# Moving the later rotations, the Newton steps and the first normalised h to GpSimd, and splitting the first store and stack, in an attention block

## The edit

- The sine parts of the rotation of batch 1, which VectorE did, and of batches 2 and 3 are made by GpSimd, as tensor_tensor with a broadcast column; their buffer moves from the scores' to V's memory.
- 1/sqrt of the variances: ScalarE takes exp(-0.5 ln v) instead of a square root, and a Newton step on GpSimd (batches 1 to 3, and the second norm's batches 0 to 2) or VectorE (the rest) follows. Table loads are issued by hand, earlier.
- VectorE's statistics of batches 2 and 3 and ScalarE's last masks, roots and first hats move between the units of batch 0.
- The stores for the first stack leave part by part as each is made; the first stack has two heads instead of one; three of the five first bias chunks are loaded behind these transfers instead of before.
- h of batch 0 is made by GpSimd during the last batch and transposed before the last unit; VectorE, not ScalarE, copies its transpose.
- The tiny additions (pool_spare) go; in batches 1 and 2 GpSimd adds all masks of blocks 3 and 4, where TensorE did a quarter.
- Fewer idle products (KEEP_ON) on TensorE; the embedding's products of batches 2 and 3 take their places. The output is stored tile by tile.

```diff
-KEEP_ON = [14, 10, 5, 8]
+KEEP_ON = [8, 3, 3, 5]
+HAT_AT, MASKS_AT = [2, 3, 4, 5], 7
+STAT_AT = [[9, 11], [25, 27]]
+ROOT_AT, STEP_AT, SCALES_AT = [15, 30], [4, 12], 2
+EMBED_ORDER = [0, 2, 3, 1]
+ROOT2_AT, STEP2_AT = 27, 11
-POOL_MASKS = 3 * HALVES
+POOL_ALONE = [[], [3, 4], [3, 4], []]
-        rotation = scores[:, 0:NT, :].rearrange("p c k -> p (c k)").rearrange("p (b t d) -> p b t d", b=2, t=NT)
+        rotation = V[:, :, :, :].rearrange("p k h w -> p (k h w)").rearrange("p (b t d) -> p b t d", b=2, t=NT)
-            return j == ON_PE or (b == 0 and blk < FIRST_ON_PE)
+            return j == ON_PE and blk not in POOL_ALONE[b] or (b == 0 and blk < FIRST_ON_PE)
...
-                    eng.dma_start(dst[:, 0, 0:1, :], term_rows[m, 0:16].rearrange("(h d) s n -> (d s) h n", h=1)).then_inc(stacked_soon, 16)
+                    eng.dma_start(dst[:, 0, 0:2, :], term_rows[m, 0:32].rearrange("(h d) s n -> (d s) h n", h=2)).then_inc(stacked_soon, 16)
...
-        def store_half(eng, side, half, done):
-            eng.wait_ge(rest2, side + 1)
-            eng.wait_ge(cast2, side + 1)
+        def store_half(eng, half, done):
             r = 64 * half
...
+            for stage, made in enumerate((cast1, cast2, rest2)):
+                for of, part, lo, hi, step in STORES:
+                    if part == stage:
+                        eng.wait_ge(made, of + 1)
...
+            load_mask(0, 1, 0)
             load_mask(1, B, 1)
-            for c in range(RING):
+            for c in range(2):
                 load_bias(0, c, first=True)
-            for side in range(2):
-                store_half(sp, side, 0, stored_first)
+            store_half(sp, 0, stored_first)
             stack(sp, 0, 0, first=True)
-            for side in range(2):
-                store_half(sp, side, 1, stored[0])
+            load_bias(0, 2, first=True)
+            store_half(sp, 1, stored[0])
+            load_bias(0, 3, first=True)
             stack(sp, 0, 1, first=True)
             store_parts(sp, 0, 1)
+            load_bias(0, 4, first=True)
...
-                pool.tensor_tensor(pool_spare[:, 2 * slot + h:2 * slot + h + 1], eps[:, :], eps[:, :], ALU.add)
...
-                pool.tensor_scalar(dst[:, :, to], src[:, :, fro], by[:, at + b:at + b + 1], None, ALU.mult).then_inc(sin_part, 1)
+                pool.tensor_tensor(dst, src, by[:, at + b:at + b + 1].broadcast_to([P, D]), ALU.mult).then_inc(sin_part, 1)
...
+            def low_means(b):
+                lo, hi = NT * b, NT * b + NT
+                rest = root_rest[:, lo:hi]
+                newton_root(rstd[:, lo:hi], sd[:, lo:hi], meanvar[:, lo:hi, 1], rest, b + 1)
+                pool.tensor_scalar(rest, meanvar[:, lo:hi, 0], -1.0, None, ALU.mult).then_inc(newton_step, 1)
...
+            def first_h():
+                last = TILES - NT
+                newton_root(rstd2[:, 0:last], sd2[:, 0:last], meanvar2[:, 0:last, 1], root_rest[:, 0:last], B + 1)
+                pool.wait_ge(v_moved, B)
+                pool.tensor_tensor(h_now, X[:, 0:NT, :], meanvar2[:, 0:NT, 0:1].broadcast_to([P, NT, D]), ALU.subtract).then_inc(h_centred, 1)
...
             pool.wait_ge(minus_done, 3)
-            for b in range(2, B):
-                pool.wait_ge(x_in[b], 16)
-                for i in range(4):
-                    turn_sine(b, i)
             pool.wait_ge(w_split, 3)
+            for b in (1, 2):
+                turn_sines(b)
+                rotate(b)
+            turn_sines(3)
+            low_means(1)
+            rotate(3)
...
+                    if first and u == ACT_LAG:
+                        act.wait_ge(sin_part, 4 * (B - 1))
...
+                    if first and u in HAT_AT:
+                        hat(NT + HAT_AT.index(u))
...
             copy_probs(B - 1, UNITS - 3)
-            deviations2(0, TILES - NT)
             copy_probs(B - 1, UNITS - 1)
+            act.preload_act_table(ACT.Gelu_apprx_sigmoid)
             copy_back(B - 1, 0)
             copy_ctx(B - 1, HALVES - 1)
-            copy_hT(0, first=True)
...
             turn(B - 1, UNITS - 2)
+            ctx_turn(B - 1, HALVES - 2)
+            pe.wait_ge(summed, B * UNITS + FREE_S)
+            turn_h(0, first=True)
             turn(B - 1, UNITS - 1)
-            ctx_turn(B - 1, HALVES - 2)
             back_turn(B - 1, 0)
             pv(B - 1, HALVES - 1)
-            turn_h(0, first=True)
+            project_out(B - 1, 0)
             ctx_turn(B - 1, HALVES - 1)
-            project_out(B - 1, 0)
...
-            sines(1)
-            first_rest(0, SIDES[0], bank_e[0])
-            statistics(1)
-            for n, m in enumerate(SIDES):
-                if n + 1 < NT:
-                    first_rest(n + 1, SIDES[n + 1], bank_e[n + 1])
-                second_rest(dve, n, m)
+            row_scales(2)
+            row_scales(3)
+            for pair_of in range(2):
+                for n in (2 * pair_of, 2 * pair_of + 1):
+                    first_rest(n, SIDES[n], bank_e[n])
+                for n in (2 * pair_of, 2 * pair_of + 1):
+                    second_rest(dve, n, SIDES[n])
             for h in range(NV):
                 v_bias(0, h, bank_t[h])
...
+            statistics(1)
```

More of the change, by code:

```diff
@@ L239, in rotate_then_attend_then_feed_forward @@
         stacked = [sem(f"stacked{i}") for i in range(2)]
-        out_in = [sem(f"out_in{i}") for i in range(2)]
+        out_in = [sem(f"out_in{t}") for t in range(NT)]
         ready = sem("ready")
@@ L344, in on_pe @@
             blk, j, q = unit(u)
-            return j == ON_PE or (b == 0 and blk < FIRST_ON_PE)
+            return j == ON_PE and blk not in POOL_ALONE[b] or (b == 0 and blk < FIRST_ON_PE)
         def pool_masks(b, u):
-            blk, j, q = unit(u)
-            return b * POOL_MASKS + 3 * blk + j + 1 - (j > ON_PE) - 3 * FIRST_ON_PE
+            through = b * UNITS + u // 2 * 2
+            return sum(not on_pe(at // UNITS, at % UNITS) for at in range(0, through + 1, 2))
         def by_dve(u):
@@ L406, in stored_before @@
             return b * (16 * len(STORES))
-        def store_half(eng, side, half, done):
-            eng.wait_ge(rest2, side + 1)
-            eng.wait_ge(cast2, side + 1)
+        def store_half(eng, half, done):
             r = 64 * half
[L413 to L417, removed]
+            for stage, made in enumerate((cast1, cast2, rest2)):
+                for of, part, lo, hi, step in STORES:
+                    if part == stage:
+                        eng.wait_ge(made, of + 1)
+                        n = (hi - lo) // step + 1
+                        eng.dma_start(term_rows[2 * of, r:r + 64, lo:hi + 1:step, :],
+                                      parts[r:r + 64, part, 2 * of:2 * of + 1, :].broadcast_to([64, n, S])).then_inc(done, 16)
         def store_parts(eng, b, i):
@@ L521, in _ @@
             with sp.Fori(0, B) as b:
[L522 to L527, removed]
+                for t in range(NT):
+                    sp.wait_ge(o_done, b * NT + t + 1)
+                    dst = out[bass.ds(b, 1), P * t:P * t + P, :].rearrange("o p d -> p (o d)")
+                    sp.dma_start(dst, o_sb[:, t, :]).then_inc(out_in[t], 16)
+            for t in range(NT):
+                sp.wait_ge(out_in[t], 16 * B)
         @block.gpsimd
@@ L574, in rotate, with turn_sines @@
+                pool.tensor_tensor(dst, src, by[:, at + b:at + b + 1].broadcast_to([P, D]), ALU.mult).then_inc(sin_part, 1)
+            def turn_sines(b):
+                pool.wait_ge(x_in[b], 16)
+                if b > 2:
+                    pool.wait_ge(pool_rotated, NT * (b - 2))
+                for i in range(4):
+                    turn_sine(b, i)
             def rotate(b):
                 pool.wait_ge(cos_part, 2 * b + 2)
-                pool.wait_ge(sin_part, 4 * (b - 1))
-                dst = X[:, NT * b:NT * b + NT, :]
@@ L579, in rotate, with newton_root, done @@
-                pool.tensor_tensor(dst, dst, rotation[:, b - 2, :, :], ALU.add).then_inc(pool_rotated, 1)
+                pool.wait_ge(sin_part, 4 * b)
+                for t in range(NT):
+                    dst = X[:, NT * b + t, :]
+                    pool.tensor_tensor(dst, dst, rotation[:, (b - 1) % 2, t, :], ALU.add).then_inc(pool_rotated, 1)
+            newton = [0]
+            def newton_root(dst, root, variance, rest, n):
+                def done(ins):
+                    newton[0] += 1
+                    ins.then_inc(newton_step, 1)
+                    pool.wait_ge(newton_step, newton[0])
+                pool.wait_ge(sd_done, n)
+                done(pool.tensor_scalar(rest, variance, EPS, -0.5, ALU.add, ALU.mult))
+                done(pool.tensor_tensor(rest, rest, root, ALU.mult))
+                done(pool.tensor_tensor(rest, rest, root, ALU.mult))
+                done(pool.tensor_scalar(rest, rest, 1.5, None, ALU.add))
+                done(pool.tensor_tensor(dst, rest, root, ALU.mult))
@@ new lines, in low_means @@
```

(84 more changed lines are left out.)

124 lines of the change are left out of this document (71 added, 53 removed).

## What the kernel has to compute

```python
out = stack([x0*ct + x1*st, -x0*st + x1*ct, x2*cp + x3*sp, -x2*sp + x3*cp], axis=-1)   # rotation
scale, shift = split(silu(sin_emb(t)) @ W_ada + b_ada)
x = ln(src) * (1 + scale) + shift
q, k, v = (x @ W + b for each), 16 heads of 16
scores = q @ k.T / 4 + attention_bias          # bias: 4 x 16 x 512 x 512, float32
scores = where(mask, -inf, scores)
x = x + (softmax(scores) @ v) @ Wo + bo
h = ln(x) * g2 + beta2
return x + gelu2(h @ W1 + b1) @ W2 + b2
```

## Where the time went without the edit

| what | value |
|---|---|
| time, median of 3 runs | 453.29 us (451.74 to 453.81) |
| the profiled execution: its own time, its span | 453.15 us, 451.4 us |
| busy: PE, DVE, ACT, POOL | 429.7, 346.5, 353.7, 281.7 us |
| first product of scores, first exponential | 38.48, 41.61 us |
| granted TensorE clock, 40 to 45 us (of full) | 0.50 |
| DMA, mean over the span | 227 GB/s |

### Profiler output for the unedited kernel

How to read it: one execution, slowest core, us unless ns; L and a number is a source line. 1 busy time by engine, 2 the same in 40 slices (tenths; PEclk the granted TensorE clock), 3 DMA queues, 4 the chain that set the end, 5 groups by cost and what they waited for, 6 DMA issues and landing times.

```text
span 451.4 us, 9952 instructions
## 1 busy us (share of the span) xinstructions
PE 429.7 (95%) x3336; PEld 326.8 (72%) x3336; DVE 346.5 (77%) x961; ACT 353.7 (78%) x608; POOL 281.7 (62%) x233
## 2 busy tenths in 40 slices
PE   6895999999999999999999999999998899999996
PEld 6672667776777777777777767777775678878885
DVE  6996788888988978988888898889996483636352
ACT  5678978999987999988888998989998462718170
POOL 0695268999998479996868797679892601020000
PEclk9997999999999999999999999999999999999999
DMA  8995899999999499999969999999903001010101
GB/s 230 346 385 153 245 333 356 309 359 319 355 307 294 157 301 333 297 357 313 290 201 307 329 307 336 318 311 267 370 8 105 1 0 48 1 46 0 48 1 46
DMA packets 71334, 102.56 MB, mean 227 GB/s; under 512 B 4598, under 2 KB 37878, under 8 KB 71286
## 3 DMA queue, kind: packets, MB, share of 16 engines
q1 hardware_dynamic: 71282, 101.96, 71.6%
q10 hardware_dynamic: 4, 0.00, 0.0%
HBM read 87.26 MB, written 14.68 MB: 226 GB/s over the span
## 4 chain that ended last, share of the span: by engine, by line
PE 76%; DVE 10%; ACT 6%; issue 4%; DMA 2%; SPq 0%; ACTq 0%; DVEq 0%
PE bank_t L961 21%; PE bank_c L972 13%; PE bank_s L946 11%; PE bank_t L1067 6%; PE bank_m L877 4%; PE bank_s L951 3%; PE bank_m L1001 3%; PE bank_c L1083 3%; PE bank_m L1083 2%; PE bank_m L887 2%; PE bank_s L1067 2%; ACT scores L737 2%; DVE scores L1284 1%; PE bank_c L979 1%; PE bank_m L1085 1%
## 5 line engine op out<-in xcount | busy, mean ns | idle before, releaser
L1284 DVE CUSTOM_DVE_ANT_0 scores<-bank_s,ring 128x512 f32<-128x512 f32 x256 | 170.6, 684 | 36.9 <-PE bank_s L946 24.2
L547 POOL TENSOR_TENSOR ring<-ring,mask_add 128x1024 f32<-128x1024 f32 x90 | 193.4, 2149 | 0.0
L737 ACT ACTIVATE scores<-scores,row_low 128x512 f32<-128x512 f32 x256 | 178.0, 724 | 13.2 <-DVE row_low L1284 12.5
L961 PE MATMUL bank_t<-cst,scores 128*128 128x128 f32 x1024 | 154.4, 273 | 1.5 <-ACT scores L737 0.7
L961 PEld LDWEIGHTS bank_t<-cst,scores 128*128 128x128 f32 x1024 | 127.4, 141 | 34.5 <-issue 4.6
L946 PE MATMUL bank_s<-stack_k,stack_q 96*128 96x512 bf16 x256 | 99.2, 388 | 6.0 <-DMA stack_k<-term_rows 5.3
L746 ACT ACTIVATE probs<-bank_t 128x512 f32<-128x512 f32 x160 | 94.9, 593 | 7.0 <-PE bank_t L961 6.6
L1294 DVE COPY probs<-bank_t 128x512 f32<-128x512 f32 x96 | 65.9, 686 | 0.2 <-PE bank_t L961 0.2
L972 PE MATMUL bank_c<-probs,V 128*32 128x256 f32 x1024 | 61.9, 382 | 0.4 <-issue 0.4
L972 PEld LDWEIGHTS bank_c<-probs,V 128*32 128x32 f32 x1024 | 30.2, 109 | 22.1 <-issue 5.2
L816 ACT ACTIVATE g_now<-bank_t,b_col 128x512 f32<-128x512 f32 x24 | 16.5, 691 | 36.6 <-PE bank_t L1067 36.5
(11 more groups left out here) (153 smaller groups left out, 593.1 us busy)
## 6 DMA issues: line engine op xcount, KB each, us to landing
ring<-in_fside_Bx16xSxS SPq DMA_DIRECT2D x128, 512.0 KB, 8.1
stack_q<-term_rows SPq DMA_DIRECT2D x15, 384.0 KB, 5.9
stack_k<-term_rows SPq DMA_DIRECT2D x15, 384.0 KB, 8.6
term_rows<-parts SPq DMA_DIRECT2D x14, 384.0 KB, 5.1
term_rows<-parts SPq DMA_DIRECT2D x14, 256.0 KB, 4.9
term_rows<-parts SPq DMA_DIRECT2D x18, 128.0 KB, 5.0
probs<-in_x SPq DMA_DIRECT2D x4, 512.0 KB, 7.1
w_raw<-in_L_cond_W SPq DMA_DIRECT2D x2, 1024.0 KB, 6.9
```

Of the source, the lines that this page charges most:

```text
L547: pool.tensor_tensor(src, src, mask_add[:, bass.ds(b * NT + q, 2), :], ALU.add).then_inc(masked, 1)
L737: act.activation(scores[:, u % NSC, :], scores[:, u % NSC, :], ACT.Exp, scale=-1.0, bias=row_low[:, u % NSC:u % NSC + 1]).then_inc(exped, 1)
L961: mm = pe.transpose(t_bank(b, u)[:, P * k:P * k + P], scores[:, u % NSC, P * k:P * k + P], ident)
L1284: dve.tensor_tensor_reduce(out=scores[:, u % NSC, :], in0=s_bank(b, u)[:, :], in1=ring[:, slot_of(b, c), u % 4 // 2, u % 2, :], scale=-1.0 ...
```

## On the chip

Run time went down by 1.3%.

| | before | changed |
|---|---|---|
| time, median of 4 runs | 452.67 us | 447.2 us (446.23 to 448.37) |
| ratio, 95% interval | | 0.9867 (0.9819 to 0.9915) |
| profiled execution: time, span | 453.15, 451.4 us | 446.23, 444.4 us |
| first exponential starts | 41.61 us | 34.12 us |
| last product with V of batch 0 starts | 121.67 us | 120.10 us |

The change made the kernel 5.5 us faster. The profiled execution of the changed kernel is the fastest of its four, so the two traces differ by 7.0 us.

What follows compares the result with a forecast made beforehand. It took TensorE as nearly always busy from 50 us on, with gains before the first scores, in TensorE's work and behind the last unit: 6 + 1.6 + 3.3 = 10.9 us, 10.3 kept, so 443.0 us, range 437.5 to 449.0.

Steps and rivals of the forecast that it cites:

- The front: Ahead of the first scores: VectorE's chain and the store shorten, ScalarE becomes the limit, first exponential near 35 us, 6 us gained.
- The new load order: Ahead of the first exponential: with three bias chunks behind the stores, the 5.40 us store should shrink.
- The sines on GpSimd: Front: twelve sines as tensor_tensor at 0.6 us each, ending near 32 us instead of 42.
- The rival: Sines stay at 1.45 us, ScalarE's hats and probability copies wait for GpSimd until 44 us, masks late: 456 us; slower 0.06.
- The body: Middle: eight mask products leave TensorE, about 0.2 us each, 1.6 us together.
- The tiny additions: Middle: GpSimd takes four more additions and loses the tiny ones; it has room; no gain counted.
- The end: Behind the last unit: earlier h of batch 0 and Gelu table load give 3 us, smaller last stores 0.3 us.
- the smaller stores: At the end: smaller last stores give 0.3 us.

Runs made afterwards that it cites:

- the eight variants of the changed kernel: The changed kernel itself (447.2 us) and seven runs of it with one edit each, from 444.74 us (half the rows) to 452.94 us (end's order undone).

## Review

### Why the prediction was right in direction and range, and nearly twice too large

It forecast 443.0 us, 10.3 us faster, from three terms: 6 us ahead of the first scores, 1.6 us in the body, 3.3 us at the end. Measured are 447.2 us and 5.5 us; the two traces differ by 7.0 us, of which 1.6 lie ahead of the end of batch 0, 1.3 in the body and 4.1 behind the last but one product with V. The main cause of the measured gain is the order of work behind the last unit: by the traces it gives 3.4 of the 7.0 us. With this order undone the kernel took 452.94 us, as long as before (452.67); that run overstates it, since TensorE's wait for the first Gelu is 1.5 us longer in it than before, and the clock fell in its profiled execution. The main cause of the missing half is that the lead at the first exponential shrinks from 7.5 us to 1.6 us by the end of batch 0.

1. The front, 6 us. At the first exponential the term is right: 34.12 instead of 41.61 us. The step that failed is to carry this lead to the end, on the ground that TensorE is nearly always busy from 50 us on. From 61 us on that ground holds, and it keeps what lead there is: TensorE is busy 25.00 of 25 us from 75 to 100 us in both kernels, and from the second to the sixth product with V of batch 0 the lead stays at 3.0 us. But 4.5 us are lost before that and 1.4 us behind it.
   - 3.2 us go between the first exponential and the first product with V (15.9 us apart, 12.6 before). ScalarE has hardly a wait there, and 3.8 us of its work, the normalised rows of batch 1 (hats) and a widening of the mask, now stand behind the first exponential instead of ahead of it: part of the early start was this shift alone. In the eight variants of the changed kernel, itself included, the distance is 14.65 to 15.86 us, whether the exponential starts at 34.1 or at 43.3 us.
   - 1.3 us go up to the second product, because GpSimd's first mask waits for a bias chunk until 54.2 us. With that chunk loaded earlier they came back there and were lost again by the third product; the time was 448.12 us.
   - 1.4 us go between the sixth and the seventh product. GpSimd's additions of the mask to the bias are late there. It has no break behind the first mask of block 4 (a block is eight units, closed by a product with V), and in seven of the eight variants the last product with V of batch 0 starts 49.5 to 49.7 us after that mask (50.85 with more work on GpSimd). The mask's bias chunk landed for it at 72.8 us before and at 70.5 after: in the changed kernel the transfers are full from 35 to 70 us; their idle time had only moved from 35–50 to 25–30 us. With half the rows of these chunks left out, GpSimd didn't wait, the mask came at 68.6 us and the time was 444.74 us. From the mask on the changed kernel needs 0.7 us more than before (49.57 against 48.86): up to the mask that holds block 6 up, a Newton step of 2.0 us (for batch 3's 1/sqrt) is put in and nine tiny additions of 0.14 us each are taken out. So 2.3 less 0.7 is the 1.6 us left.
2. The new load order. The prediction counted on three bias chunks behind the first stores. That was right, and it was needed: with all five ahead the first exponential came at 43.34 us and the time was 452.44 us.
3. The sines on GpSimd. Forecast 0.6 us each, measured 0.74 (two of them 1.19); the last ended at 35.1 us instead of 32, near the first exponential. The rival, 1.45 us each and 456 us in all, did not come.
4. The body, 1.6 us from eight mask products at 0.2 us. About right: the body is 1.3 us shorter, and with the products put back it took 1.5 us longer in the trace (448.79 us in all).
5. The tiny additions (one element per partition ahead of each mask), taken as free because GpSimd has room. Wrong for batch 0: put back, they cost 1.3 us there. The Newton step among its masks was given no price and cost 2.0 us.
6. The end, 3.3 us: 4.1 us in the traces. The first h is transposed before the last product with V, so the first product with W1 starts 3.8 us after that product's start instead of 5.8 (340.88 to 344.71, before 344.25 to 350.07): 2.0 us. ScalarE no longer waits for the last statistics and loads a table ahead of the first Gelu, for which TensorE waited 1.4 us. These two are the order's 3.4 us. Another 0.5 us lie between the last but one and the last product with V (6.5 us instead of 7.0); they stayed when the order was undone. The rest is 0.2 us, where the smaller stores were to give 0.3. The two parts of the order were undone together, not one by one.
7. TensorE's clock. Fewer idle products were listed in the change, but no price was put on them. In the changed kernel TensorE is busy 2.38 of the 5 us from 10 to 15 us; its profiled run kept the full clock (2.4 GHz), while the run with the additions put back, busy 2.63 us there, fell to a granted clock of 0.50 (1.2 GHz) from 15 to 20 us, and its first exponential came 2.1 us later. The four executions of the changed kernel span 444.4, 445.2, 445.6 and 446.6 us at mean clocks of 0.999, 0.996, 0.996 and 0.992, so the profiled one, without a fall, is the best of them; what a fall at the front costs at the end wasn't tried alone.

What stays open: whether the 3.2 us ahead of the first product with V would stay if ScalarE's hats and mask widening were taken away from there. The traces put them on ScalarE; no run moved this work.

### What to carry to other kernels

A lead at the start of a pipeline is worth what is left of it where the slowest stream next waits. Take a mark that returns with every block, and compare its distances before and after: where they are equal the lead is kept, and where they differ look for the wait that ends last. A first mark that comes sooner because its engine's other work was put behind it is not yet a lead. If the wait is for a transfer, count the transfers' idle time on both sides; moving the idle time doesn't add bytes per second. What is gained in a tail behind the last unit stays, since nothing behind it can take it back.

### What the runs showed of the hardware

A bias transfer to 64 partitions instead of 128 moved half the bytes in about the same time: 168 to 191 GB/s at a full DMA share, against 334 GB/s from 50 to 70 us in the changed kernel. The Trainium skill states the reason under "SBUF — State Buffer", section "Door 1: The DMA port swizzle": partitions 0 to 63 reach only 8 of the 16 ports, with a limit of about 218 GB/s. The traces agree: no window of 5 us between 55 and 75 us in that run is above 212 GB/s.

On GpSimd a product of 256 strided elements per partition with a column took 1.45 us as tensor_scalar (before, up to 2.30 us) and 0.74 us as tensor_tensor with the column broadcast (after, up to 1.19 us). The buffer that it writes changed as well; no run has the one change without the other. For dense additions the Trainium skill, "GPSIMD Engine Reference", section "3.1 Elementwise — side-by-side cycle accounting", has 4,497 ns for 2,048 elements; the masks here agree to 5%, with 2,145 ns for 1,024.

After 2.93 us without work, in a stretch where TensorE was busy 2.44 of 5 us, the granted clock was 0.72 over the next 6 us, between its two levels of 0.50 and 1.00 (1.2 and 2.4 GHz), and 18 products took 5.98 us instead of 4.24: 1.7 us, more than half the wait's length again. In the kernel before, behind a wait of 1.43 us at that place, the clock stayed at 1.00 and the same products took 4.38 us.
